# Panel loops written out for every engine, three gather and select buffers instead of two, gathers that read the kept row numbers

## The chip, the cores and the metric

The kernel runs on one core of a Trainium2 chip. The metric is the device time of one execution in microseconds (us); lower is better. Engines are named as the profile names them: PE is TensorE (PEld its weight loads), DVE is VectorE, ACT is ScalarE, POOL is GpSimd, SP is SyncE.

## The reference

Two graph layers over 4096 nodes with 128 features and a sparse adjacency matrix given as a dense 4096 x 4096 float32 array (67 MB), each followed by a residual and a layer norm:

```python
# layer 0: graph attention, 4 heads of 32 features
Wh = (x @ W0.T).reshape(n, 4, 32)
e = score_l[:, :, None] + score_r.T[None, :, :]
e = where(e >= 0, e, 0.2 * e); e = where(adj + I > 0, e, -inf)
out = elu(einsum('nhm,mhd->nhd', softmax(e, axis=2), Wh))
x = layernorm(x + out)
# layer 1: normalised graph convolution
A2 = adj + 2 * I; dis = rsqrt(sum(A2, axis=1))
x = layernorm(x + relu((A2 * dis[:, None] * dis[None, :]) @ x @ W1.T + b))
```

## The kernel before

The 4096 rows are cut into 8 panels (`PANELS`) of 4 tiles (`TILES`) of 128 rows. The kernel reads the whole adjacency once, in pass 1, finds the few neighbours of each row, and works on a list of edges from then on. The edge list of a panel has 9 chunks (`CHUNKS`) of 128 edges.

**Pass 1** is a software pipeline written by hand. Each engine runs its own list of turns, and semaphores tie them together. What happens to panel q:

- SP loads the panel's adjacency columns in 8 loads of 1 MB (`load`, L323) into a ring of 8 places. A load waits for its place (packed by PE) and for the load three before it.
- PE packs the bits into words (`pack`, L391), ACT copies the words to SBUF (`words`, L588).
- DVE `find` (L748 to L814) gets each row's neighbours and its degree; PE `firsts` adds up degrees; DVE `place` writes the spread masks (L839), with ACT's distances (L597); PE `hand_out` (L466 to L470) gives each edge its row's data; ACT copies them (L651); DVE `index` (L849 to L870) works out the row number to gather for each edge, writes it to `idx` for the gather and again to `all_idx`, kept for pass 2.
- POOL gathers the 9 chunks of table rows by indirect DMA (`gather`, L350) into `gathered`, and writes 4 of the 9 chunks of `select` (`choose`, L311, `SHARE`). DVE `slot` writes the other five, and `by_slot` (L882) from the gathered rows.
- PE `slots` (L435), DVE `greatest` (L899 to L927), PE `shifts` (L481), DVE `weigh` (L947), PE `add_up` (L493), DVE `attend` and `moment`, then ACT writes the scaled rows to memory and the residual to `hidden`.

A turn q of DVE holds find(q), attend and moment of panel q-3, greatest(q-2); then place(q) and weigh(q-2); then slot(q-1); then index(q). A turn t of PE holds slots(t-3), four packs of panel t, firsts(t-1), shifts(t-3), two packs, hand_out(t-1), two packs, add_up(t-3). The end of PE's turn t runs beside the end of DVE's turn t-1, and pack(t) is complete only after hand_out(t-1). In turns without packs PE runs some matmuls whose result is not used (`keep_warm`, L424).

`gathered` and `select` have two places, by the parity of the panel. So gather(q) waits for idx_ready(q) and for add_up(q-2):

```python
pool.wait_ge(idx_ready, q + 1)
wait(pool, att_summed, q - 1)
gather(table_rows, TAB, half, rows_gathered[half], None)
```

**Pass 2** gathers the scaled rows with the same indices. DVE copies `all_idx` of the panel back to `idx` (L1043) once the gather two panels back has landed, waits for the sum two panels back, and writes all 9 chunks of `select`. POOL gathers, PE adds (L551) and multiplies with the weights (L558), DVE and ACT finish the rows (L1055 to L1068, L678), and ACT stores them. POOL starts pass 2 when all scaled rows have landed.

**The loops.** `pipeline` writes out the first panels and the drain; the panels between run in a loop of the program on each engine, two turns in a body, with operand addresses and semaphore values computed from a register. For the passes of several stages the first 4 turns are written out (the loop runs turns 4 and 5, then 6 and 7), for POOL's and for PE's second pass the first 2. SP's loads of panels 1 to 7 are a loop with one panel in its body.

## Time and profile before

| what | value |
|---|---|
| median of 3 runs | 408.07 us (405.31 to 410.42) |
| profiled execution | 405.46 us, its span 403.7 us |
| mean granted TensorE clock | 0.705 |
| DVE busy | 244.2 us, 61% |
| PE busy | 220.3 us, 55% |
| POOL busy | 168.7 us, 42% |
| ACT busy | 118.5 us, 29% |
| chain that ended last | DMA 28%, DVE 21%, issue 14%, POOL 14%, PE 11% |

The span is what lies between the first and the last instruction of the profiled execution; the 1.8 us around it belong to its time. In the rows below, a line of a timeline has the start in us, the busy time in us, the engine, the line of the kernel, the operation, what it writes and reads, how many instructions were merged (x8), and in brackets the idle time of the engine ahead of it and what ended that.

### The profile page before, as it was taken

The numbers are of one execution on the slowest core, as the hardware profiler recorded it, in microseconds if no ns is written. First come the engines' busy times: TensorE is split into PE (matmuls) and PEld (weight loads), VectorE is DVE, ScalarE is ACT, GpSimd is POOL, SyncE is SP. The second block draws the span as 40 slices with busy tenths as digits, with TensorE's granted clock in tenths as the row PEclk, the third lists the DMA queues.
The fourth block names the chain that finished last, engine by engine and source line by source line (L and its number), as shares of the span: only waits on it lengthen the run. The fifth ranks groups of instructions, "written<-read, shape, count | busy, mean of one in ns | idle before, by whom it ended". The sixth has DMA issues, their size and how long they took to land.

```text
span 403.7 us, 8147 instructions
## 1 busy us (share of the span) xinstructions
PE 220.3 (55%) x2580; PEld 187.6 (46%) x2586; DVE 244.2 (61%) x1233; ACT 118.5 (29%) x349; POOL 168.7 (42%) x180
## 2 busy tenths in 40 slices
PE   7922123255591843906705718878058695868740
PEld 3922112255491843906705608555036573647530
DVE  2010734869889899897598897774814453555330
ACT  3610121040413513505214424413511332332302
POOL 0000004728138074281570481730077777777700
PEclk9975555555585685775855857978668889896965
DMA  6999999999999999999710110300012333323210
GB/s 180 396 426 412 395 413 414 395 420 412 424 414 411 417 413 377 384 417 397 257 35 0 48 41 28 81 9 26 27 45 54 77 81 80 72 55 80 78 34 30
DMA packets 22298, 88.34 MB, mean 219 GB/s; under 512 B 4082, under 2 KB 8691, under 8 KB 14068
## 3 DMA queue, kind: packets, MB, share of 16 engines
q1 hardware_dynamic: 11700, 71.73, 44.1%
q0 software_dynamic: 4608, 9.74, 9.5%
q10 hardware_dynamic: 5952, 6.42, 4.5%
q8 instruction: 16, 0.26, 0.3%
q14 instruction: 22, 0.18, 0.1%
HBM read 81.46 MB, written 6.42 MB: 218 GB/s over the span
## 4 chain that ended last, share of the span: by engine, by line
DMA 28%; DVE 21%; issue 14%; POOL 14%; PE 11%; ACT 4%; SPq 4%; DVEq 1%; POOLq 0%; ACTq 0%
DMA s_ring<-adj_cols 23%; POOL s_gathered L350 13%; DMA s_gathered<-scaled_rows,s_idx 5%; DVE s_where L752 3%; SPq L323 2%; PE s_ps_att L493 2%; DVE s_top L748 2%; PE s_ps_att L551 2%; DVE s_spread L839 1%; ACT s_words_sb L588 1%; PE s_ps_words L424 1%; PE s_ps_shift L481 1%; DVE s_stats L995 1%; PE s_ps_slot L435 1%; DVE s_att L977 1%
## 5 line engine op out<-in xcount | busy, mean ns | idle before, releaser
L350 POOL DMA_INDIRECT s_gathered<-table_rows,s_idx x72 | 71.8, 997 | 165.6 <-PE s_ps_att L493 73.5
L350 POOL DMA_INDIRECT s_gathered<-scaled_rows,s_idx x72 | 69.3, 963 | 48.9 <-DMA scaled_rows<-s_scaled 27.2
L391 PE MATMUL s_ps_words<-s_pack_w,s_ring 128*128 128x8 bf16 x1024 | 33.5, 173 | 52.3 <-DMA s_ring<-adj_cols 52.0
L391 PEld LDWEIGHTS s_ps_words<-s_pack_w,s_ring 128*128 128x128 bf16 x1024 | 30.6, 103 | 54.7 <-DMA s_ring<-adj_cols 54.1
L551 PE MATMUL s_ps_att<-s_select,s_gathered 128*128 128x256 f32 (+1 forms) x144 | 32.5, 376 | 19.1 <-DMA s_gathered<-scaled_rows,s_idx 19.0
L551 PEld LDWEIGHTS s_ps_att<-s_select,s_gathered 128*128 128x128 f32 x144 | 25.9, 206 | 27.8 <-DMA s_gathered<-scaled_rows,s_idx 24.8
L493 PE MATMUL s_ps_att<-s_gathered,s_select 128*128 128x132 f32 x240 | 38.3, 332 | 1.0 <-DVE s_gathered L947 1.0
L493 PEld LDWEIGHTS s_ps_att<-s_gathered,s_select 128*128 128x128 f32 x240 | 36.8, 242 | 2.0 <-DVE s_gathered L947 2.0
L435 PE MATMUL s_ps_slot<-s_by_slot,s_select 128*128 128x64 f32 x240 | 32.1, 299 | 2.6 <-POOL s_select L311 2.6
L748 DVE MAX8 s_top<-s_words_sb 128x8 f32<-128x128 f32 x64 | 13.2, 278 | 33.2 <-ACT s_words_sb L588 27.4
L435 PEld LDWEIGHTS s_ps_slot<-s_by_slot,s_select 128*128 128x128 f32 x240 | 31.6, 216 | 2.8 <-issue 2.8
L443 PE MATMUL s_ps_first<-s_degree_w,s_before_w 128*128 128x4 bf16 (+1 forms) x8 | 1.5, 182 | 56.4 <-DVE s_degree_w L814 56.4
L597 ACT ACTIVATE s_distance<-s_cst,s_off_middle 128x512 f16<-128x512 f32 (+1 forms) x32 | 20.2, 683 | 28.1 <-DVE s_off_middle L822 28.1
L311 POOL TENSOR_SCALAR s_select<-s_cst,s_edge_data 128x256 f32<-128x256 f32 (+1 forms) x32 | 27.4, 868 | 0.4
L443 PEld LDWEIGHTS s_ps_first<-s_degree_w,s_before_w 128*128 128x128 bf16 x8 | 0.8, 103 | 57.0 <-issue 41.0
L424 PE MATMUL s_ps_words<-s_row_data,s_ones_w 128*128 128x512 bf16 x94 | 26.6, 434 | 1.0 <-issue 0.9
L311 DVE TENSOR_SCALAR s_select<-s_cst,s_all_row 128x256 f32<-128x256 f32 (+1 forms) x72 | 19.7, 355 | 7.4 <-PE s_ps_att L551 7.4
L466 PE MATMUL s_ps_edge<-s_row_data,s_spread 128*128 128x22 bf16 (+1 forms) x120 | 12.2, 182 | 16.0 <-DVE s_spread L839 16.0
L588 ACT ACTIVATE s_words_sb<-s_ps_words 128x256 f32<-128x256 f32 x32 | 11.8, 383 | 29.9 <-PE s_ps_words L391 29.9
L1043 DVE COPY s_idx<-s_all_idx 128x9 int32<-128x9 int32 (+1 forms) x8 | 1.4, 173 | 30.2 <-DMA s_gathered<-scaled_rows,s_idx 30.2
L466 PEld LDWEIGHTS s_ps_edge<-s_row_data,s_spread 128*128 128x128 bf16 x120 | 10.5, 106 | 16.5 <-issue 11.1
L1055 DVE SCALAR_TENSOR_TENSOR s_att<-s_ps_shift,s_dis,s_bias_sb 128x128 f32<-128x128 f32 x32 | 9.0, 341 | 14.0 <-PE s_ps_shift L558 13.9
(153 smaller groups left out, 500.5 us busy)
## 6 DMA issues: line engine op xcount, KB each, us to landing
s_ring<-adj_cols SPq DMA_DIRECT2D x64, 1024.0 KB, 8.3
table_rows<-s_table ACTq DMA_DIRECT2D x4, 544.0 KB, 11.4
s_hidden<-x_cols SPq DMA_DIRECT2D x4, 512.0 KB, 6.0
scaled_rows<-s_scaled ACTq DMA_DIRECT2D x8, 256.0 KB, 2.3
out<-s_result ACTq DMA_DIRECT2D x8, 256.0 KB, 2.5
s_gathered<-table_rows,s_idx POOLq DMA_INDIRECT x72, 5.7
s_gathered<-scaled_rows,s_idx POOLq DMA_INDIRECT x72, 2.7
s_cst<-consts SPq DMA_DIRECT2D x1, 212.5 KB, 2.5
```

The lines of the kernel that those rows point to most:

```text
L311: eng.tensor_scalar(select[:, half, c, 0:hi - lo], cst[:, C_ROWS + lo:C_ROWS + hi], row, None, ALU.is_equal)\
L350: pool.indirect_dma_start(out=gathered[:, half, c, 0:width], out_offset=None, in_=source, in_offset=bass.IndirectOffsetOnAxis(ap=idx[:, ha ...
L391: ins = nc.tensor.matmul(ps_words[:, j, block:WORDS:BLOCKS], lhsT=values[:, b, j * P:(j + 1) * P, 1], rhs=pack_w[:], start=True, stop=True)
L424: nc.tensor.matmul(ps_words[:, 0:2, :].rearrange("p j w -> p (j w)"), lhsT=ones_w[:], rhs=row_data[:].rearrange("p t s -> p (t s)")[:, 0:B ...
L435: ins = nc.tensor.matmul(slot_out[:, j, :], lhsT=select_cols(half, c, j), rhs=by_slot[:, c, :, :].rearrange("p s h -> p (s h)"), start=(c ...
L466: nc.tensor.matmul(edge_out[:, c, :], lhsT=rows, rhs=row_data[:, t, 0:TAKEN], start=(j == TILES_OF[c][0]), stop=True, skip_group_check=True)
L493: ins = nc.tensor.matmul(att_out[:, j // 2, j % 2, :], lhsT=select_cols(half, c, j), rhs=gathered[:, half, c, 0:D + HEADS], start=(c == WI ...
L551: ins = nc.tensor.matmul(out_cols[:, cols], lhsT=gathered[:, half, c, 0:D], rhs=select[:, half, c, 0:len(TILES_OF[c]) * P], start=False, s ...
L588: nc.scalar.activation(words_sb[:, j, :], ps_words[:, j, :], ACT.Copy, accum_out=packed_sum[:, one(TILES * q + j)]).then_inc(words_summed, 1)
L597: nc.scalar.activation(distance[:, j, 0:(hi - lo) * P], cst[:, C_EDGES + lo * P:C_EDGES + hi * P], ACT.Abs, bias=off_middle[:, j:j + 1]).t ...
L748: mark(*(nc.vector.max(top[:, 0, j, 8 * s:8 * s + 8], w) for j, s, w in sides))
L752: mark(*(nc.vector.max_index(where[:, j, 8 * s:8 * s + 8], top[:, 0, j, 8 * s:8 * s + 8], w) for j, s, w in sides))
```

## The change

`pipeline` writes out all turns; SP's panel loop too. `gathered`, `select` and their semaphores get three places (`DEPTH`), taken by q % 3, and the waits on att_summed and agg_done reach back three panels. `idx` is gone: index writes `all_idx` at once, and both passes gather from it, so DVE's copies in pass 2, their semaphore and their waits are gone too. To make room, `hidden` and the transposed x (`x_t`) share the place of `x_sb`; SP waits for the last projection before it loads `x_sb`.

```diff
+DEPTH = 3
...
+        hidden = x_sb
+        x_t = x_sb[:].rearrange("p b d -> p (b d)")
...
-        idx = sb("idx", [P, 2, CHUNKS], I32)
-        gathered = sb("gathered", [P, 2, CHUNKS, TAB])
+        gathered = sb("gathered", [P, DEPTH, CHUNKS, TAB])
 
         line_sb = gathered[0:1, :, :, :].rearrange("o k c d -> o (k c d)")[:, 0:LINE]
 
-        select = sb("select", [P, 2, CHUNKS, SPAN * P])
+        select = sb("select", [P, DEPTH, CHUNKS, SPAN * P])
...
-        def pipeline(eng, turn, stages):
-
-
-
-            peeled = 4 if stages > 1 else 2
-            for q in range(peeled):
-                turn(q, q % 2, [k for k in range(stages) if q - k >= 0])
-            with eng.Fori(peeled // 2, PANELS // 2) as u:
-                for half in range(2):
-                    turn(2 * u + half, half, list(range(stages)))
-            for q in range(PANELS, PANELS + stages - 1):
-                turn(q, q % 2, [k for k in range(stages) if q - k < PANELS])
-
-        def choose(eng, half, c, row, done):
+        def pipeline(turn, stages):
+
+
+
+            for q in range(PANELS + stages - 1):
+                turn(q, q % 2, [k for k in range(stages) if 0 <= q - k < PANELS])
+
+        def choose(eng, q, c, row, done):
 
             lo, hi = TILES_OF[c][0] * P, (TILES_OF[c][-1] + 1) * P
-            eng.tensor_scalar(select[:, half, c, 0:hi - lo], cst[:, C_ROWS + lo:C_ROWS + hi], row, None, ALU.is_equal)\
+            eng.tensor_scalar(select[:, q % DEPTH, c, 0:hi - lo], cst[:, C_ROWS + lo:C_ROWS + hi], row, None, ALU.is_equal)\
                 .then_inc(done, 1)
...
+            sp.wait_ge(proj_done, BLOCKS)
             sp.dma_start(x_sb[:], x_rows.rearrange("(b p) d -> p b d", p=P)).then_inc(x_loaded, 16)
-            with sp.Fori(1, PANELS) as q:
+            for q in range(1, PANELS):
                 for k in range(LOADS):
                     load(q, k)
...
-            def gather(source, width, half, done, late, early=CHUNKS):
+            def gather(source, width, q, done, late, early=CHUNKS):
 
                 pool.sem_inc(pool_gate, 1)
                 for c in range(CHUNKS):
                     pool.indirect_dma_start(
-                        out=gathered[:, half, c, 0:width], out_offset=None, in_=source,
-                        in_offset=bass.IndirectOffsetOnAxis(ap=idx[:, half, c:c + 1], axis=0))\
-                        .then_inc(done if c < early else late, 16)
+                        out=gathered[:, q % DEPTH, c, 0:width], out_offset=None, in_=source,
+                        in_offset=bass.IndirectOffsetOnAxis(ap=all_idx[:, q, c:c + 1], axis=0))\
+                        .then_inc((done if c < early else late)[q % DEPTH], 16)
 
 
             pool.wait_ge(table_stored, 16 * PIECES)
@@ -358,23 +353,22 @@
             def turn(q, half, now):
 
                 pool.wait_ge(idx_ready, q + 1)
-                wait(pool, att_summed, q - 1)
-                gather(table_rows, TAB, half, rows_gathered[half], None)
+                wait(pool, att_summed, q + 1 - DEPTH)
+                gather(table_rows, TAB, q, rows_gathered, None)
                 for c in range(SHARE):
-                    choose(nc.gpsimd, half, c, edge_data[:, half, c, ROW:ROW + 1], share_ready)
-
-            pipeline(pool, turn, 1)
+                    choose(nc.gpsimd, q, c, edge_data[:, half, c, ROW:ROW + 1], share_ready)
+
+            pipeline(turn, 1)
 
             pool.wait_ge(att_summed, PANELS)
             for half in range(2):
                 pool.wait_ge(scaled_free[half], 16 + 16 * PANELS // 2)
 
             def turn(q, half, now):
-                pool.wait_ge(idx2_ready, q + 1)
-                wait(pool, agg_done, q - 1)
-                gather(scaled_rows, D, half, rows2_gathered[half], rows2_late[half], EARLY)
-
-            pipeline(pool, turn, 1)
+                wait(pool, agg_done, q + 1 - DEPTH)
+                gather(scaled_rows, D, q, rows2_gathered, rows2_late, EARLY)
+
+            pipeline(turn, 1)
...
-                pe.wait_ge(rows2_gathered[half], 8 * EARLY * (q - half) + 16 * EARLY)
+                pe.wait_ge(rows2_gathered[q % DEPTH], 16 * EARLY * (q // DEPTH + 1))
                 for c in range(CHUNKS):
                     if c == EARLY:
-                        pe.wait_ge(rows2_late[half], 8 * (CHUNKS - EARLY) * (q - half + 2))
+                        pe.wait_ge(rows2_late[q % DEPTH], 16 * (CHUNKS - EARLY) * (q // DEPTH + 1))
...
-                nc.vector.tensor_scalar(idx[:, half, :], edge_pos[:], -1.0, None, ALU.add).then_inc(idx_ready, 1)
-                mark(nc.vector.tensor_scalar(all_idx[:, one(q), :], edge_pos[:].unsqueeze(1), -1.0, None, ALU.add),
-                     nc.vector.tensor_copy(all_row[:, one(q), :], data[:, :, ROW].unsqueeze(1)))
+                nc.vector.tensor_scalar(all_idx[:, q, :], edge_pos[:], -1.0, None, ALU.add).then_inc(idx_ready, 1)
+                mark(nc.vector.tensor_copy(all_row[:, one(q), :], data[:, :, ROW].unsqueeze(1)))
...
-                    wait(dve, rows2_gathered[half], 8 * EARLY * (q - half))
-                    gated()
-                    wait(dve, rows2_late[half], 8 * (CHUNKS - EARLY) * (q - half))
-                    nc.vector.tensor_copy(idx[:, half:half + 1, :], all_idx[:, one(q), :]).then_inc(idx2_ready, 1)
-                    wait(dve, agg_done, q - 1)
+                    wait(dve, agg_done, q + 1 - DEPTH)
                     for c in range(CHUNKS):
-                        choose(nc.vector, half, c, all_row[:, one(q), c:c + 1], select2_ready)
+                        choose(nc.vector, q, c, all_row[:, q, c:c + 1], select2_ready)
```

## Rows read from the trace of the kernel before

**Rows 1.** The strip of 40 slices of 10.1 us: tenths of DMA busy time

```profile
DMA  6999999999999999999710110300012333323210
```

**Rows 2.** Timeline of DVE: the start of find for panels 3 to 7

```profile
112.07 1.65 DVE L748 MAX8 s_top<-s_words_sb 128x8 f32<-128x128 f32 x8 [1.66 <-ACT s_words_sb L588]
137.67 1.65 DVE L748 MAX8 s_top<-s_words_sb 128x8 f32<-128x128 f32 x8 [0.54 <-ACT s_words_sb L588]
164.44 1.65 DVE L748 MAX8 s_top<-s_words_sb 128x8 f32<-128x128 f32 x8 [0.38 <-ACT s_words_sb L588]
196.59 1.65 DVE L748 MAX8 s_top<-s_words_sb 128x8 f32<-128x128 f32 x8 [5.71 <-issue]
222.83 1.65 DVE L748 MAX8 s_top<-s_words_sb 128x8 f32<-128x128 f32 x8 [0.38 <-ACT s_words_sb L588]
```

**Rows 3.** Timeline of PE: the first half of pack(7)

```profile
197.84 1.75 PE L391 MATMUL s_ps_words<-s_pack_w,s_ring 128*128 128x8 bf16 x64
```

**Rows 4.** Timelines in pass 2: POOL's first and last gather, PE's sum(0)

```profile
292.89 1.53 POOL L350 DMA_INDIRECT s_gathered<-scaled_rows,s_idx  x1 [27.23 <-DMA scaled_rows<-s_scaled]
...
382.93 0.94 POOL L350 DMA_INDIRECT s_gathered<-scaled_rows,s_idx  x1 [0.30 <-issue]
...
307.01 1.14 PE L551 MATMUL s_ps_att<-s_select,s_gathered 128*128 128x256 f32 x6 [0.45 <-DMA s_gathered<-scaled_rows,s_idx]
```

**Rows 5.** Timelines of DVE and ACT: the last of turn 5, of words(6)

```profile
190.70 0.17 DVE L870 COPY s_all_row<-s_edge_data 128x9 f32 x1
...
190.96 0.22 ACT L588 ACTIVATION_READ_ACCUMULATOR s_words_sb<-s_ps_words  x1
```

**Rows 6.** Timeline of DVE: L789 of turn 3 and of turn 7

```profile
124.33 0.52 DVE L789 MAX8 s_keys<-s_all_keys 128x8 f32<-128x48 f32 x4
...
235.43 0.53 DVE L789 MAX8 s_keys<-s_all_keys 128x8 f32<-128x48 f32 x4
```

**Rows 7.** Timeline of PE: hand_out(6) and (7), first line and what follows

```profile
218.14 0.20 PE L466 MATMUL s_ps_edge<-s_row_data,s_spread 128*128 x1 [2.58 <-DVE s_spread L839]
...
219.97 1.00 PE L391 MATMUL s_ps_words<-s_pack_w,s_ring 128*128 128x8 bf16 x32
...
243.89 0.20 PE L466 MATMUL s_ps_edge<-s_row_data,s_spread 128*128 128x22 bf16 x1 [3.40 <-DVE s_spread L839]
...
245.12 4.80 PE L493 MATMUL s_ps_att<-s_gathered,s_select 128*128 128x132 f32 x30
```

**Rows 8.** Timelines of DVE and POOL: by_slot(6), index(7), gather(7)

```profile
244.94 0.74 DVE L882 TENSOR_TENSOR s_by_slot<-s_edge_mask,s_gathered 128x576 f32<-128x576 f32 x1
...
247.52 0.17 DVE L868 TENSOR_SCALAR s_idx<-s_edge_pos 128x9 int32<-128x9 f32 x1
...
250.71 1.03 POOL L350 DMA_INDIRECT s_gathered<-table_rows,s_idx  x1 [8.82 <-PE s_ps_att L493]
```

**Rows 9.** Timelines of PE and DVE: add_up(6), by_slot(7), slots(7), shift_parts(7), shifts(7)

```profile
259.66 3.64 PE L493 MATMUL s_ps_att<-s_gathered,s_select 128*128 128x132 f32 x30 [0.49 <-DVE s_gathered L947]
...
264.05 0.80 DVE L882 TENSOR_TENSOR s_by_slot<-s_edge_mask,s_gathered 128x576 f32<-128x576 f32 x1 [2.20 <-DMA s_gathered<-table_rows,s_idx]
...
265.91 4.71 PE L435 MATMUL s_ps_slot<-s_by_slot,s_select 128*128 128x64 f32 x30 [2.60 <-POOL s_select L311]
...
273.16 0.17 DVE L919 TENSOR_TENSOR s_shift_parts<-s_row_max,s_shift_parts 128x16 bf16<-128x16 f32 x1
...
275.63 0.89 PE L481 MATMUL s_ps_shift<-s_shift_parts,s_spread 128*128 128x4 bf16 x30
```

**Rows 10.** Stretches: length, busy us of PE, PEld, DVE, ACT, POOL, granted clock, DMA

```profile
256.00:258.00 2.00, 0.85 (x26) 0.62 (x25) 1.47 (x11) 0.35 (x2) 1.68 (x2) 1.00 0.31 70
...
268.00:270.00 2.00, 2.00 (x12) 2.00 (x11) 1.32 (x2) 0.55 (x1) 0.00 (x0) 0.51 0.00 0
```

**Rows 11.** Timelines of PE and SP: the last projections, the load of x_sb

```profile
20.80 0.40 PE L416 MATMUL s_ps_first<-s_proj_w,s_hidden 128*128 128x136 f32 x2
...
31.12 0.86 SPq L339 DMA_DIRECT2D s_x_sb<-x_rows  x1
```

More of the change, by code:

```diff
@@ L183, in sparse_path @@
         all_row = sb("all_row", [P, PANELS, CHUNKS])
-        hidden = sb("hidden", [P, BLOCKS, D])
-        x_t = hidden[:].rearrange("p b d -> p (b d)")
         words_sb = sb("words_sb", [P, TILES, WORDS])
@@ L269, in sparse_path @@
         edges_spread, edges_saved, idx_ready = sem("edges_spread"), sem("edges_saved"), sem("idx_ready")
-        rows_gathered = [sem(f"rows_gathered{i}") for i in range(2)]
+        rows_gathered = [sem(f"rows_gathered{i}") for i in range(DEPTH)]
         vec_slot, vec_max, vec_score, vec_weight = sem("vec_slot"), sem("vec_max"), sem("vec_score"), sem("vec_weight")
@@ L283, in sparse_path @@
         vec_flag, bad_ready, bad_summed, flag_set = sem("vec_flag"), sem("bad_ready"), sem("bad_summed"), sem("flag_set")
-        idx2_ready, select2_ready = sem("idx2_ready"), sem("select2_ready")
-        rows2_gathered = [sem(f"rows2_gathered{i}") for i in range(2)]
-        rows2_late = [sem(f"rows2_late{i}") for i in range(2)]
+        select2_ready = sem("select2_ready")
+        rows2_gathered = [sem(f"rows2_gathered{i}") for i in range(DEPTH)]
+        rows2_late = [sem(f"rows2_late{i}") for i in range(DEPTH)]
         now_ready, agg_done, agg_saved, lin_done = sem("now_ready"), sem("agg_done"), sem("agg_saved"), sem("lin_done")
@@ L449, in firsts, with select_cols @@
                 ins.then_inc(first_done, 1)
-            def select_cols(half, c, j):
+            def select_cols(q, c, j):
                 k = j - TILES_OF[c][0]
-                return select[:, half, c, k * P:(k + 1) * P]
+                return select[:, q % DEPTH, c, k * P:(k + 1) * P]
             def spread_cols(half, c, j):
@@ L528, in turn @@
                     add_up(q - 3, past)
-            pipeline(pe, turn, 4)
+            pipeline(turn, 4)
             pe.wait_ge(bad_ready, 1)
@@ L560, in turn @@
                 ins.then_inc(lin_done, 1)
-            pipeline(pe, turn, 1)
+            pipeline(turn, 1)
         @block.scalar
@@ L655, in _ @@
                 act.sem_inc(scaled_free[half], 16)
-            pipeline(act, turn, 5)
+            pipeline(turn, 5)
             for half in range(2):
@@ L687, in turn @@
                     nc.scalar.activation(agg_cols[:], agg_out[past], ACT.Copy).then_inc(agg_saved, 1)
-            pipeline(act, turn, 3)
+            pipeline(turn, 3)
             for half in range(2):
@@ L937, in weigh @@
                 dve.wait_ge(score_exp, q + 1)
-                mark(nc.vector.scalar_tensor_tensor(out=gathered[:, half, :, D:D + HEADS], in0=edge_p[:], scalar=FAR,
+                mark(nc.vector.scalar_tensor_tensor(out=gathered[:, q % DEPTH, :, D:D + HEADS], in0=edge_p[:], scalar=FAR,
                                                     in1=other[:].unsqueeze(2).to_broadcast([P, CHUNKS, HEADS]),
@@ L944, in weigh @@
                 settle()
-                rows = gathered[:, half, :, 0:D].rearrange("p c (h d) -> p c h d", h=HEADS)
+                rows = gathered[:, q % DEPTH, :, 0:D].rearrange("p c (h d) -> p c h d", h=HEADS)
                 for c in range(0, CHUNKS, BATCH):
@@ L1021, in turn @@
                 alternate(*([index(q, half)] if 0 in now else []))
-            pipeline(dve, turn, 4)
+            pipeline(turn, 4)
             mark, settle, link, taken = counter(dve, vec_flag, 0, 0)
@@ L1070, in turn @@
                     assert taken() == TWO, ("TWO", taken())
-            pipeline(dve, turn, 3)
+            pipeline(turn, 3)
             dve.wait_ge(flag_set, 1)
```

20 lines of the change are left out of this document (10 added, 10 removed).

## The prediction

> **What bounds the kernel now.** I read the 40-slice strip first, then the chain of waits, then each engine's timeline where the chain runs. The strip [rows 1] shows the DMA engines full for 20 slices (about 200 us), which invites the reading that the adjacency stream sets pass 1. It does so only at first. The chain hops along DMA pieces until panel 3's words arrive at 110 us; from there it is DVE work with short visits to PE and ACT. The starts of find for panels 3 to 7 [rows 2] say the same: the idle time ahead of them is 1.66, 0.54 and 0.38 us, so DVE is the engine that is awaited from find(3) on. DMA has run ahead by then: the 64 matmuls that pack the first half of panel 7 start at 197.84 with no idle ahead of them [rows 3], and DMA is nearly empty in slice 21 [rows 1].
>
> After find(7) the chain goes through three places: gather(7) at 250.71, the drained turns for panels 6 and 7 up to 289.9, and pass 2, which begins with its first gather at 292.89 and is a row of 72 gathers to 382.93, then 20.8 us from that last start to the end of the span.
>
> **Edit 1: pass 2 with three buffers and no index copy.** The first and the last of the 72 gathers start 90.04 us apart, 71 steps of 1.27 us [rows 4], although each is busy 0.94; the timeline has a gap of 0.30 after every one of them, whatever wait stands ahead. No wait for a buffer or an index ever opens a longer gap, since panel 0 is summed by 308.15 us [rows 4], while panel 2's first gather, the 19th, comes at about 292.89 + 18 x 1.27 = 315.8. So the third buffer, the dropped copies (8 of 0.17 us on DVE) and the waits that go with them are hidden by POOL's own pace: worth 0. The cover is complete: POOL would need a pace under 1.27 for any of it to show. A small cost: DVE now does three panels of selects at the start instead of two, 2.25 us more, beside the first gathers; the one gather that ran at the start of such a burst took 1.53 instead of 0.94 [rows 4]. I charge 0.3, between 0 and 0.6.
>
> **Edit 2: loops written out, the turn of the loop.** DVE ends turn 5 at 190.87; panel 6's words are complete at 191.18; find(6) starts at 196.59 after 5.71 idle that nothing in the profile releases [rows 2, 5]. This is just where DVE's loop closes (its body holds turns 4 and 5, then 6 and 7), and none of the other find starts has such a gap. I read it as the loop's jump back. It lies on the path: saving 196.59 - 191.18 = 5.4, less a normal hand-over, 5.3. The Trainium skill speaks on both sides. Its page Runtime: NRT & Kernel Launch, section Instruction fetch mechanics, says that a taken branch to code outside the fetched window waits for a fetch by DMA, while straight code is fetched ahead: by that rule the stop goes. Its page Advanced Engine Details and Errata, section Control Flow Timing, puts a compare-and-branch at about 0.11 us: by that alone the jump is not the stop, the saving is 0.1, and the stop may return; what that would give is the second rival below.
>
> **Edit 2, addresses held in registers.** Inside the loop the operands need register work. DVE: from find's start to L789 turn 3 (already written out) takes 12.26 us, turn 7 (in the loop) 12.60, the same instructions [rows 6]: 0.34; with the second half, which the rows don't show, I take 0.4. PE: hand_out takes 243.89 to 245.12 = 1.23 us where it is written out and 218.14 to 219.97 = 1.83 in the loop [rows 7], and the next find waits on it through pack and ACT: 0.6. Four turns of DVE (4 to 7) and four hand_outs (3 to 6) have this: 4 x 0.4 + 4 x 0.6 = 4.0. Bounds: 2.4, if only the PE part shows; and 5.9, if turns 4 to 6 (26.77, 26.89 to the ready words, 26.24) fall to 24.95, which is turn 3's 25.60 less 0.65, plus that 0.6 for turn 3 and 0.3 for turn 7 [rows 2, 5]. I take 4.0, since turn 7's 12.60 shows what registers alone do. The index step also loses one DVE instruction of 0.17, which stands behind the index: 0. Up to 110 us nothing here shows, because find(0) to find(3) wait for DMA.
>
> **Edit 3: three buffers in pass 1.** Gathers 2 to 7 of the table wait for add_up two panels back, and this wait holds POOL for 73.5 us in all. For the earlier panels it costs nothing: DVE's by_slot(6) at 244.94 has no idle ahead of it [rows 8]. Only the last counts. index(7) is done at 247.69, add_up(5) at 249.92, gather(7) starts 0.79 later at 250.71 [rows 7, 8]. With the third buffer it waits for the index alone and starts at 247.69 + 0.8 = 248.5: 2.2 us earlier. Its followers are late now: DVE's by_slot stood 2.20 idle for the rows, and slots(7) on PE 2.60 for the last of POOL's selects [rows 9]. After the change DVE is ready for by_slot 2.2 earlier with nothing to spare, and slots(7) starts at 263.7, just after add_up(6) ends at 263.3 [rows 9]. So 2.2 at least.
>
> A second part hangs on PE's clock. PE is idle from 263.3 to 265.9, then the granted clock falls from 1.00 to 0.51 (the level of 1.2 GHz) slots(7) takes 4.71 us, keep_warm(14) follows, and shifts(7) starts at 275.63, although DVE had shift_parts ready at 273.33 [rows 9, 10]. After the change PE idles 0.4 there; in 256 to 258 it was idle over 1 us with the clock at 1.00 throughout [rows 10]. If the clock stays up, slots(7) takes well under 4.71 and PE is no longer late: shifts(7) starts with shift_parts at 273.33 - 2.2 = 271.1 instead of 275.63, 4.5 earlier in all. I take 4.5; the low end is 2.2.
>
> **Other edits, nothing.** x_sb shares its place with hidden and the transposed x, so SP waits for the 32nd projection before it loads x_sb. The last projection ends at 21.2 us and SP comes to that load at 31.1 [rows 11]; the seven panels of loads queued behind it are not delayed. SP's loop itself costs 0.07 us of register work for each load of 2.4 us. PE, ACT and POOL show no stop where their loops close. In pass 1 gathers start about 3 us earlier in each turn and meet other DVE work; the single DVE instructions that are stretched from 0.17 to 0.5 or so now may move, 0 on balance, plus or minus 0.5 us for the whole.
>
> **Sum.** 5.3 + 4.0 + 4.5 - 0.3 = 13.5 us off the profiled execution: 405.46 (span 403.7 and 1.8 around it) to 392.0. That execution is near the fastest of the three timed (405.31 to 410.42, median 408.07, 2.6 above it). I put the new median half of that, 1.3, above the sum: **393.3**.
>
> **Rivals.**
> First, PE's clock falls in turn 8 all the same: 4.5 becomes 2.2, and the time is 395.6. For it: it did fall there once, to 0.51. Against it: the row of 256 to 258 [rows 10]. Chance 0.17.
>
> Second, the 5.3 us stop is no jump back, or moves elsewhere: DVE pays it once in straight code too. 393.3 + 5.3 = 398.6. For it: one instance, in a stretch with full DMA, and PE, ACT and POOL close their loops without a stop. Against it: DVE's straight code before 190 and after 248 has no such gap. Chance 0.15.
>
> Third, the other side: straight code costs more than it saves. DVE's code for turns 4 to 7 now has to be fetched once per turn while DMA is full; if each of these four turns stopped for 5.3 us on DVE, the path from find(4) on would grow by 21.2, to 392.0 + 21.2 = 413.2, and 414.5 with the offset. It is slower than before from the third stop (392.0 + 15.9 = 407.9 against 405.46). Against it: turns 0 to 5 are fetched for the first time now as well and show none. Chance 0.05.
>
> Fourth, the third buffer does nothing in turn 8, because POOL or PE turns out to be held by something else behind add_up(5): the 4.5 is gone, 397.8. Against it: the index row. Chance 0.08.
>
> The forecast has 0.55. The **range** goes from 389.5 (5.9 instead of 4.0 for the registers, and a median on the sum: 392.0 - 1.9, less the 0.5 of moved stretches) to 399.5 (the second rival with 2.4 for the registers would be 400.2; I stop a little short of it). It leaves out the third rival and the ends. What a measurement of this kernel can tell from no change is 2%, about 8 us: faster than 399.9 has 0.91, within 2% 0.07, slower than 416.2 has 0.02.
>
> **What would show it.** find(5) to find(6) on DVE about 26 us instead of 32.15, with no idle over 1 us; hand_out at 1.2 us for every panel; gather(7) starting 0.8 us after index(7); clock 1.00 under slots(7); shifts(7) directly after shift_parts; 72 gathers in pass 2 still over about 90 us, and pass 2 from its first gather to the end still 111 us. The prediction is wrong if a gap without a releaser turns up in DVE's written-out turns, or if find(4) and later wait for DMA again, or if pass 2 changes by more than 1 us.

## The result and the profile after

The changed kernel takes 390.27 us (median of 4 executions, 389.32 to 390.55) against 406.88 us for the kernel before, timed beside it (4 executions, 405.31 to 410.42). The ratio is 0.958, with a 95% interval of 0.951 to 0.965: faster. Timed again beside other kernels it gave 391.36 and 389.91 (0.964 and 0.965). The forecast was 393.3 with a range of 389.5 to 399.5. The profiled execution of the kernel after took 390.30 us with a span of 388.6, against 405.46 and 403.7 before: 15.16 us less, where the sum forecast 13.5. Its 7341 instructions are 806 fewer.

First the page of after: its span, the DMA strip (slices of 9.7 us) and two groups of gathers (busy us and mean ns, then the idle time before them and what ended most of it).

```profile
span 388.6 us, 7341 instructions
...
DMA  5999999999999999999941202200022332322211
...
L345 POOL DMA_INDIRECT s_gathered<-table_rows,s_all_idx x72 | 70.9, 984 | 150.8 <-DVE s_all_idx L862 120.9
L345 POOL DMA_INDIRECT s_gathered<-scaled_rows,s_all_idx x72 | 71.8, 997 | 48.2 <-DMA scaled_rows<-s_scaled 26.6
```

The strip has the shape of [rows 1]: nothing happened to the adjacency stream, and find(3) starts at 111.85, 0.22 us earlier than in [rows 2]. The table's gathers now name DVE's index as what ended most of their idle time, not add_up. Next the timeline of DVE in the kernel after, the starts of find(3) to find(7), to be laid beside [rows 2]:

```profile
111.85 1.65 DVE L742 MAX8 s_top<-s_words_sb 128x8 f32<-128x128 f32 x8 [1.58 <-ACT s_words_sb L582]
...
136.03 1.64 DVE L742 MAX8 s_top<-s_words_sb 128x8 f32<-128x128 f32 x8
...
160.74 1.65 DVE L742 MAX8 s_top<-s_words_sb 128x8 f32<-128x128 f32 x8
...
185.15 1.64 DVE L742 MAX8 s_top<-s_words_sb 128x8 f32<-128x128 f32 x8
...
209.50 1.65 DVE L742 MAX8 s_top<-s_words_sb 128x8 f32<-128x128 f32 x8
...
233.56 0.17 DVE L862 TENSOR_SCALAR s_all_idx<-s_edge_pos 128x9 int32<-128x9 f32 x1
```

The stop of 5.71 us is gone, and there is no bracket at all behind four of the five starts: DVE never waits for words again. The turns are 24.18, 24.71, 24.41 and 24.35 us, where [rows 2] have 25.60, 26.77, 32.15 and 26.24. From find(3) to index(7) it is 121.71 us instead of 135.45 (the index in [rows 8] minus the find in [rows 2]): 13.74 of the 15.1 us of span went here. Now the end of pass 1 in the kernel after, timelines of POOL, PE and DVE, beside [rows 8] and [rows 9]:

```profile
234.55 1.03 POOL L345 DMA_INDIRECT s_gathered<-table_rows,s_all_idx  x1 [9.79 <-DVE s_all_idx L862]
...
237.18 0.23 DVE L960 TENSOR_TENSOR s_quotient<-s_self_prob,s_ps_att 128x8 f32<-128x8 f32 x2 [2.78 <-PE s_ps_att L487]
...
250.09 0.74 DVE L875 TENSOR_TENSOR s_by_slot<-s_edge_mask,s_gathered 128x576 f32<-128x576 f32 x1
...
251.83 3.46 PE L429 MATMUL s_ps_slot<-s_by_slot,s_select 128*128 128x64 f32 x30
...
259.22 0.17 DVE L912 TENSOR_TENSOR s_shift_parts<-s_row_max,s_shift_parts 128x16 bf16<-128x16 f32 x1
259.45 0.90 PE L475 MATMUL s_ps_shift<-s_shift_parts,s_spread 128*128 128x4 bf16 x30 [1.14 <-DVE s_shift_parts L912]
...
276.60 3.90 POOL L345 DMA_INDIRECT s_gathered<-scaled_rows,s_all_idx  x1 [26.58 <-DMA scaled_rows<-s_scaled]
```

And the granted clock in two stretches of the kernel after (the columns of [rows 10]):

```profile
250.00:252.00 2.00, 2.00 (x20) 2.00 (x19) 1.88 (x7) 0.00 (x0) 0.02 (x1) 1.00 0.03 8
...
254.00:256.00 2.00, 2.00 (x17) 1.53 (x17) 1.26 (x2) 0.61 (x1) 0.00 (x0) 1.00 0.00 0
```

slots(7) now runs with the clock at 1.00 and takes 3.46 us, where [rows 9, 10] have 4.71 and 0.51. The way to pass 2 is best read with index(7) as zero:

| us after index(7) starts | before | after |
|---|---|---|
| gather(7) | 3.19 | 0.99 |
| by_slot(7), DVE | 16.53 | 16.53 |
| shift_parts(7), DVE | 25.64 | 25.66 |
| shifts(7), PE | 28.11 | 25.89 |
| first gather of pass 2 | 45.37 | 43.04 |

The gather starts 2.2 us earlier, yet DVE comes to by_slot(7) no earlier; the 2.3 us that this stretch gained came behind it, because PE was no longer late for shifts(7). In the kernel before DVE waited 2.20 us for the gathered rows there, now it doesn't wait. Its selects for panel 7, the instructions ahead of by_slot(7), are longer (first the kernel before, then the changed one):

```profile
260.52 1.33 DVE L311 TENSOR_SCALAR s_select<-s_cst,s_edge_data 128x256 f32<-128x256 f32 x5
```

```profile
248.24 1.94 DVE L305 TENSOR_SCALAR s_select<-s_cst,s_edge_data 128x256 f32<-128x256 f32 x5
```
 From its first gather to the end of the span pass 2 takes 112.0 us (388.6 - 276.6), before 110.8: 1.2 more. So -0.22 - 13.74 - 2.33 + 1.2 = -15.1.

### The profile page after: what moved, and what is told of

Same layout as the page of the kernel before. It is cut to its first block, busy times and chain, and to the rows that moved or that the text cites. A ratio compares the mean times of both kernels' runs of the same rounds, so it can differ in the third digit from the quotient of the medians.

```text
span 388.6 us, 7341 instructions
## 1 busy us (share of the span) xinstructions
PE 216.8 (56%) x2586; PEld 184.9 (48%) x2586; DVE 236.5 (61%) x1217; ACT 118.6 (31%) x349; POOL 170.4 (44%) x180
## 4 chain that ended last, share of the span: by engine, by line
DVE 31%; DMA 25%; POOL 18%; issue 9%; PE 7%; ACT 4%; SPq 4%; POOLq 0%; DVEq 0%; ACTq 0%
DMA s_ring<-adj_cols 24%; POOL s_gathered L345 18%; PE s_ps_att L487 4%; DVE s_where L746 3%; SPq L317 2%; DVE s_top L742 2%; DVE s_gathered L940 2%; DVE s_stats L988 2%; DVE s_att L965 2%; PE s_ps_shift L475 2%; DVE s_att_exp L980 1%; DVE s_spread L833 1%; DVE s_att L984 1%; DVE s_att L970 1%; ACT s_att_exp L623 1%
## 5 line engine op out<-in xcount | busy, mean ns | idle before, releaser
L345 POOL DMA_INDIRECT s_gathered<-table_rows,s_all_idx x72 | 70.9, 984 | 150.8 <-DVE s_all_idx L862 120.9
L345 POOL DMA_INDIRECT s_gathered<-scaled_rows,s_all_idx x72 | 71.8, 997 | 48.2 <-DMA scaled_rows<-s_scaled 26.6
L487 PE MATMUL s_ps_att<-s_gathered,s_select 128*128 128x132 f32 x240 | 42.8, 358 | 0.7 <-DVE s_gathered L940 0.7
L487 PEld LDWEIGHTS s_ps_att<-s_gathered,s_select 128*128 128x128 f32 x240 | 41.4, 268 | 2.0 <-DVE s_gathered L940 2.0
L429 PE MATMUL s_ps_slot<-s_by_slot,s_select 128*128 128x64 f32 x240 | 30.8, 292 | 0.0
L429 PEld LDWEIGHTS s_ps_slot<-s_by_slot,s_select 128*128 128x128 f32 x240 | 30.5, 209 | 0.0
L437 PE MATMUL s_ps_first<-s_degree_w,s_before_w 128*128 128x4 bf16 x8 | 1.5, 184 | 43.2 <-DVE s_degree_w L808 43.2
L418 PE MATMUL s_ps_words<-s_row_data,s_ones_w 128*128 128x512 bf16 x100 | 25.5, 402 | 0.0
L460 PE MATMUL s_ps_edge<-s_row_data,s_spread 128*128 128x22 bf16 x120 | 10.5, 181 | 15.1 <-DVE s_spread L833 15.1
L681 ACT ACTIVATE s_agg_cols<-s_ps_att 128x512 f32<-128x512 f32 x8 | 4.8, 597 | 40.6 <-PE s_ps_att L545 40.6
```

The source lines that it names most:

```text
L345: pool.indirect_dma_start(out=gathered[:, q % DEPTH, c, 0:width], out_offset=None, in_=source, in_offset=bass.IndirectOffsetOnAxis(ap=all_ ...
L418: nc.tensor.matmul(ps_words[:, 0:2, :].rearrange("p j w -> p (j w)"), lhsT=ones_w[:], rhs=row_data[:].rearrange("p t s -> p (t s)")[:, 0:B ...
L429: ins = nc.tensor.matmul(slot_out[:, j, :], lhsT=select_cols(q, c, j), rhs=by_slot[:, c, :, :].rearrange("p s h -> p (s h)"), start=(c == ...
L460: nc.tensor.matmul(edge_out[:, c, :], lhsT=rows, rhs=row_data[:, t, 0:TAKEN], start=(j == TILES_OF[c][0]), stop=True, skip_group_check=True)
L487: ins = nc.tensor.matmul(att_out[:, j // 2, j % 2, :], lhsT=select_cols(q, c, j), rhs=gathered[:, q % DEPTH, c, 0:D + HEADS], start=(c == ...
```

## Experiments

The experiments form three groups, each timed on one chip beside runs of the kernel before, whose medians there were 405.76, 406.59 and 406.31 us (11 runs each). A time has its lowest and highest run behind it in brackets, a ratio its 95% interval.

**DVE's loop alone written out.**

```
-            pipeline(dve, turn, 4)
+            written(turn, 4)
```

> The kernel before with one difference: DVE's turns of pass 1 are written out; its register work and its jump back are gone, the other engines keep their loops. Theory (the 5.7 us stop is DVE's jump back, and register operands cost DVE 0.4 us a turn): find(6) follows panel 6's words at once, find-to-index of turns 4 to 7 falls by about 0.4 us each, the start of pass 2 comes 5.3 + 1.6 = 6.9 us earlier, time about 7 us below the kernel before. Rival (a stop that straight code has too): a gap of 5 us or so without a releaser stays somewhere in DVE's turns 4 to 7, and the gain is 1.6 us.

Measured: 398.10 us (393.28 to 400.34), ratio 0.978 (0.970 to 0.985), 253 instructions fewer. In its profile, taken of the slowest of the four, find(6) comes at 190.59 with 0.55 idle ahead of it; find(3) to index(7) takes 128.19 instead of 135.45. The stop belongs to DVE's own loop: written out, DVE's straight code doesn't have it. The 7.3 us are the stop's 5.3 and about 2 more.

**DVE's loop kept, with a body of four turns that runs once.**

```
+            with eng.Fori(1, 2) as u:
+                for k in range(4):
+                    turn(4 * u + k, k % 2, list(range(stages)))
```

> The kernel before with DVE's loop of pass 1 changed to a body of four turns (4 to 7) that is run once: all register work stays, no jump back to an earlier turn is taken. Theory (jump back): the 5.7 us stop is gone, register cost stays, time 5.3 us below the kernel before. Rival (register work or the fetch of straight code makes the stop): it stays or moves, time as before.

Measured: 396.46 us (395.57 to 399.89), ratio 0.980 (0.974 to 0.987), find(3) to index(7) 128.05. DVE's timeline at find(6):

```profile
189.65 1.64 DVE L758 MAX8 s_top<-s_words_sb 128x8 f32<-128x128 f32 x8 [0.54 <-ACT s_words_sb L598]
```

The stop is gone here too. But the kernel has 7897 instructions, 3 more than the one before it: a loop of one round was built with constants, so no register work was left in it. It repeats the first experiment and doesn't part the jump from the registers.

**PE's loop alone written out.**

```
-            pipeline(pe, turn, 4)
+            written(turn, 4)
```

> The kernel before with PE's turns of pass 1 alone written out. Theory (hand_out with register operands costs 0.6 us of PE in each of panels 3 to 6, on the path to the next find): hand_out 1.2 us for all panels, index to follow its spread masks in 4.0 instead of 4.4 us, DVE's stop of 5.7 us unchanged, time 2.4 us below the kernel before (up to 3.4 if the whole 0.8 us by which the changed kernel hands over faster is PE's). Rival (the hand-over is bound by DVE's own register work): under 1 us.

Measured: 402.76 us (401.54 to 405.43, 8 runs), ratio 0.993 (0.989 to 0.996). DVE's timeline at find(6):

```profile
194.00 1.65 DVE L753 MAX8 s_top<-s_words_sb 128x8 f32<-128x128 f32 x8 [6.04 <-issue]
```

The stop stays, so it has nothing to do with PE. What PE's loop gives shows at two places of each turn: from the fourth spread to the index 4.02 us instead of 4.30 to 4.42, and from the index to the next find, where the stop doesn't stand, 0.44 to 0.49 instead of 0.78 to 0.86. find(3) to index(7) takes 132.57, 2.9 less.

**The changed kernel with two buffers.**

```
-DEPTH = 3
+DEPTH = 2
```

> The changed kernel with DEPTH = 2 instead of 3: everything written out, two places, gathers wait for the sum two panels back again. Theory (the third place pays only through gather(7), and costs in pass 2 by a longer burst of selects on DVE): gather(7) starts about 3 us later after its index (wait for add_up(5)) and the start of pass 2 comes 2 us later than in the changed kernel; the first gather of pass 2 takes about 1.5 instead of 3.9 us, which gives 2.4 back: time within 1 us of the changed kernel, 390 to 391. Rival A (the third place is worth its 4.5 us of the forecast): 394 to 395. Rival B (earlier gathers also keep POOL's writes off DVE's find, worth 0.5 to 0.8 us a turn): turns 4 to 6 are 0.5 to 0.8 us longer from find to the degree, time 392 to 394.

Measured: 395.69 us (394.59 to 396.56), ratio 0.976 (0.972 to 0.981), where the changed kernel has 0.958 to 0.965: the third buffer is worth 4 to 6 us by the medians. The two were not timed beside each other; by the ratios it is 4.5 to 7.6. The expectation that it is worth next to nothing is out. Timelines of POOL (gather(7), the first gather of pass 2) and DVE (index(7)) of this kernel:

```profile
239.22 1.03 POOL L345 DMA_INDIRECT s_gathered<-table_rows,s_all_idx  x1 [8.87 <-PE s_ps_att L487]
...
281.68 1.69 POOL L345 DMA_INDIRECT s_gathered<-scaled_rows,s_all_idx  x1 [28.07 <-DMA scaled_rows<-s_scaled]
...
235.72 0.17 DVE L862 TENSOR_SCALAR s_all_idx<-s_edge_pos 128x9 int32<-128x9 f32 x1
```

From index(7) to pass 2 it takes 45.96 us; the three executions of the changed kernel show 43.04, 43.35 and 42.58. That is 2.6 to 3.4 us more, over the 2.2 of the gather alone and under the forecast 4.5. Single executions scatter by as much, though: among the kernels with two buffers this stretch takes from 43.57 us (the second experiment) to 48.11 (the third), by the clock that PE gets: slots(7) takes 4.24 us in the one and 6.63 in the other. It is the medians above that carry the verdict. Slots(7) itself tells the kernels apart: with two buffers PE idles 2.17 to 2.96 us ahead of it and it takes 4.24 to 6.64 us in each of five profiles, while the three executions of the changed kernel have at most 1.07 of idle and 3.46 to 3.53. Unforeseen is a second part: find(3) to index(7) takes 124.13 instead of 121.71, 2.4 us that the forecast had put at 0. It sits between degree and the fourth spread: 4.8 us with two buffers (5.66 in turn 5) and 4.17 with three (4.52 in turn 4), over the five turns 3.7 us, of which the stretch from find to degree gives back 1.3 (15.6 instead of 15.8 in most turns). DVE's instructions there are stretched. Here are the same two in this kernel, then in the changed one, both from turn 6:

```profile
202.22 0.53 DVE L920 TENSOR_TENSOR s_row_max<-s_self_score,s_shift 128x16 f32<-128x16 f32 x1
...
204.48 0.59 DVE L833 TENSOR_SCALAR s_spread<-s_distance,s_degree 128x384 bf16<-128x384 f16 x1
```

```profile
201.04 0.17 DVE L920 TENSOR_TENSOR s_row_max<-s_self_score,s_shift 128x16 f32<-128x16 f32 x1
...
202.97 0.32 DVE L833 TENSOR_SCALAR s_spread<-s_distance,s_degree 128x384 bf16<-128x384 f16 x1
```

And POOL's selects, which follow the nine gathers, in the same order of kernels:

```profile
202.27 3.32 POOL L305 TENSOR_SCALAR s_select<-s_cst,s_edge_data 128x128 f32<-128x128 f32 x4
```

```profile
197.09 3.33 POOL L305 TENSOR_SCALAR s_select<-s_cst,s_edge_data 128x128 f32<-128x128 f32 x4
```

With two buffers the gathers start late and the selects fall on the spreads; with three they fall 3.8 us earlier in the turn, counted from its find, on other work. That asks for a test of its own.

**The changed kernel, POOL's selects moved back to the spreads.**

```
+                if 2 <= q < PANELS - 1:
+                    pool.wait_ge(counted, q + 2)
                 for c in range(SHARE):
```

> The changed kernel; POOL's four selects of panels 2 to 6 wait until DVE has counted the next panel's degrees, so that they stand beside place and weigh, about where they stood with two buffers. Theory (the third buffer shortened turns 3 to 7 because it moved POOL's writes away from DVE's instructions around place): degree to last spread mask 4.8 instead of 4.17 us, turns 0.4 to 0.6 us longer, gather(7) about 2 us later, time about 392.5. Rival (it was something else of the third buffer, such as the gathers themselves): turns as in the changed kernel, 390.5.

Measured: 390.58 us (389.36 to 391.14), ratio 0.962 (0.957 to 0.968), beside 389.91 for the changed kernel on the same chip. POOL's selects of turn 6 start at 201.30, and the stretch from degree to the fourth spread grows to 4.93 us, as foretold. But the part from find to degree shrinks from 15.8 to 15.3, so that find(3) to index(7) takes 122.87, 1.1 more than the 121.82 beside it. So where the selects fall moves the stretching about, and on balance explains about half of the 2.4 us: it makes the spreads longer by 3.4 us over the five turns, nearly the 3.7 of two buffers, but gives 2.3 back from find to degree, where two buffers give only 1.3. There the nine gathers differ: those of turn 6 start at 186.36 here and at 190.98 with two buffers. No run tests whether they are the cause of the rest.

**The changed kernel again, and with DVE's selects of pass 2 put off.** DVE's selects for panels 1 and 2 wait for the first six gathers of the panel before:

```
+                    if q in (1, 2):
+                        dve.wait_ge(rows2_gathered[(q - 1) % DEPTH], 16 * EARLY * ((q - 1) // DEPTH + 1))
```

> The changed kernel again, as the reference for the two kernels beside it: 390 us, first gather of pass 2 3.9 us long.

> The changed kernel; in pass 2 DVE writes the selects of panels 1 and 2 only after the first six gathers of the panel before have landed, so 9 selects instead of 27 stand at the start of pass 2. Theory (POOL's first gather is held until DVE's unbroken run of selects ends): the first gather takes about 1.0 instead of 3.9 us, all 72 come 2.9 us earlier, time 387.4; each of the two delayed runs of 9 may cost a gather 0.3. Rival (the first gather after a long idle of POOL is slow by itself, or the delay only moves to the later runs of selects): no gain, 390.

Measured: 391.36 us (389.24 to 391.95) for the changed kernel, 389.75 (388.56 to 393.70) with the selects put off; 1.6 us in the medians, within the scatter, where 2.9 was expected. DVE's burst of selects and the second gather in the changed kernel (its first gather stands above), then both in this one:

```profile
273.03 6.56 DVE L305 TENSOR_SCALAR s_select<-s_cst,s_all_row 128x128 f32<-128x128 f32 x27
...
280.80 0.94 POOL L345 DMA_INDIRECT s_gathered<-scaled_rows,s_all_idx  x1 [0.30 <-issue]
```

```profile
276.78 2.23 DVE L305 TENSOR_SCALAR s_select<-s_cst,s_all_row 128x128 f32<-128x128 f32 x9
...
280.36 1.03 POOL L345 DMA_INDIRECT s_gathered<-scaled_rows,s_all_idx  x1 [30.70 <-DMA scaled_rows<-s_scaled]
281.69 0.95 POOL L345 DMA_INDIRECT s_gathered<-scaled_rows,s_all_idx  x1 [0.30 <-issue]
```

In the changed kernel the first gather takes 3.90 us and ends at 280.50, 0.9 after the 27 selects (279.59). With selects put off it takes 1.03, and first to last start shrinks from 92.51 (369.11 is the last) to 90.77. The next two kernels, which have this edit too, show 1.03 again and 90.18 and 89.54, the other two executions of the changed kernel 3.89, 92.58 and 92.17. The gather is held by the burst, and not slow because POOL had been idle: here it had been idle for 30.70 us. In the kernel before the 18 selects end at 293.84 and the gather of 1.53 us [rows 4] at 294.42, 0.6 behind them: what counts is how long the burst goes on once the gather has begun. The Trainium skill, page SBUF — State Buffer, section SBUF: two separate sides, has a rule for this: a transfer issued from GpSimd can't have its descriptors written while VectorE runs an operation in a mode of two ports and so holds the pair that the two engines share. The gather that ends 0.9 us behind the burst agrees with it, though no row shows the ports or that these selects run in such a mode.

**Also more work for PE ahead of add_up(5).** The same kernel with eight more keep_warm matmuls in turn 8:

```
+                    if q == PANELS:
+                        pe.wait_ge(words_summed, TILES * PANELS)
+                        keep_warm(8)
```

> The kernel of the late selects, and in turn 8 PE runs eight matmuls whose result is not used in its idle time between shifts(5) and hand_out(7). Theory (add_up(5) takes 5.98 us at the lower clock and DVE waits 2.78 us for it): granted clock 1.00 under add_up(5), which takes about 3.7 us, DVE's attend(5) starts 2 us earlier, time 385.5. Rival (the filler delays hand_out and index(7), or gather(7) and POOL's selects are late next, so that the gain is eaten): 387 to 388.

Measured: 389.34 us (384.52 to 390.49), ratio 0.957 (0.950 to 0.965), the lowest median of all, though its interval overlaps that of the changed kernel beside it (391.36); 385.5 was expected. First what it was to repair, two stretches of the changed kernel (length, busy us of PE, PEld, DVE, ACT and POOL, then the granted clock and DMA), with add_up(5) in its PE timeline:

```profile
222.00:224.00 2.00, 0.00 (x0) 0.00 (x0) 1.97 (x20) 0.00 (x0) 2.00 (x4) 0.50 0.18 35
...
234.00:236.00 2.00, 2.00 (x11) 2.00 (x11) 0.41 (x1) 1.26 (x4) 1.14 (x2) 0.50 0.34 131
```

```profile
231.17 5.98 PE L487 MATMUL s_ps_att<-s_gathered,s_select 128*128 128x132 f32 x30
```

PE had been idle for 8.89 us up to 225.6; the granted clock is 0.50 (1.2 GHz) from 220 to 236, for all of add_up(5) but its last 1.2 us. Its timeline with the eight matmuls, and DVE's by_slot(7):

```profile
227.00 3.26 PE L418 MATMUL s_ps_words<-s_row_data,s_ones_w 128*128 128x512 bf16 x8
...
231.57 3.62 PE L487 MATMUL s_ps_att<-s_gathered,s_select 128*128 128x132 f32 x30
...
250.25 3.53 PE L429 MATMUL s_ps_slot<-s_by_slot,s_select 128*128 128x64 f32 x30 [1.43 <-DVE s_by_slot L878]
...
260.79 5.16 PE L487 MATMUL s_ps_att<-s_gathered,s_select 128*128 128x132 f32 x30 [0.49 <-DVE s_gathered L943]
```

```profile
249.28 0.83 DVE L878 TENSOR_TENSOR s_by_slot<-s_edge_mask,s_gathered 128x576 f32<-128x576 f32 x1 [1.05 <-DMA s_gathered<-table_rows,s_all_idx]
```

add_up(5) falls from 5.98 to 3.62 us. But now by_slot(7) waits 1.05 us for the rows of gather(7): it comes 15.24 us after index(7) instead of 16.53, and of that 1.3 nothing is left at pass 2 (43.15 after index(7), against 43.04 and 43.35), since add_up(7), at a granted clock of 0.63 and 0.52 in 260 to 264, then took 5.16 us.

**And twenty instead of fourteen in turns 9 and 10**, to hold the clock for add_up(7):

```
-                        keep_warm(14)
+                        keep_warm(20)
```

> The kernel of the late selects and the filler in turn 8, with 20 instead of 14 unused matmuls in turns 9 and 10. Theory (PE's idle 1.4 to 1.7 us ahead of shifts lets the clock fall under add_up(6) or add_up(7), which then takes 5.2 to 6.6 us): add_up(7) 3.64 us in each run, spread of the runs smaller, median 387.5 to 388. Rival (the filler itself makes shifts late when the clock is down): 389 to 390.

> The changed kernel once more, as the reference on this chip: 390 to 391.5 us.

Measured: 390.46 us (388.68 to 391.07), and 389.91 (389.57 to 394.86) for the changed kernel beside it: no gain. Add_up(7) took 3.64 us as expected, but slots(7) and the twenty matmuls themselves ran for the most part at the lower clock (0.50 from 252 to 260), and shifts(7), wanted at 258.9, came only behind them. PE's timeline:

```profile
250.35 6.03 PE L429 MATMUL s_ps_slot<-s_by_slot,s_select 128*128 128x64 f32 x30 [1.85 <-POOL s_select L305]
256.17 7.00 PE L418 MATMUL s_ps_words<-s_row_data,s_ones_w 128*128 128x512 bf16 x20
263.01 0.89 PE L475 MATMUL s_ps_shift<-s_shift_parts,s_spread 128*128 128x4 bf16 x30
```

**What a jump back costs.** Loops of two rounds that write one column at a time, ahead of pass 1 and again behind pass 2, with 16 and with 600 instructions in the body; the rest of the kernel is unchanged.

```
+            for n in (16, 600):
...
+                with dve.Fori(1, 3) as u:
+                    dve.wait_ge(done, n * (u - 1) + 1)
+                    for i in range(n):
+                        nc.vector.memset(cells[:, i:i + 1], 0.0).then_inc(done, 1)
```

> The changed kernel with loops added that only write zeros to unused cells, two rounds each: on DVE ahead of find(0), while DMA is full, a body of 16 instructions and one of 600; the same two behind pass 2, while DMA is nearly empty. The time is longer by some 100 us and says nothing; read is the gap between the last write of round 1 and the first of round 2. Theory (a jump back costs a fetch of code when the body is long, and DVE waits for that fetch behind the kernel's own transfers): no gap above 0.5 us for the body of 16 at either place, about 5 us for the body of 600 while DMA is full, 1 to 3 us while it is empty. Rival (the stop in the kernel before was no jump): no gap above 0.5 us anywhere.

This kernel ran once and took 463.93 us, which says nothing. DVE's timeline with DMA full. The first two lines are the two rounds of 16; then come rows of the 600, x128 being 128 instructions on end, and the second round begins at 56.10:

```profile
24.02 0.48 DVE L1023 MEMSET s_scaled<- 128x1 f32 x16
24.88 0.48 DVE L1023 MEMSET s_scaled<- 128x1 f32 x16 [0.37 <-DVE s_scaled L1023]
...
31.29 3.64 DVE L1023 MEMSET s_scaled<- 128x1 f32 x128 [1.32 <-issue]
36.95 3.63 DVE L1023 MEMSET s_scaled<- 128x1 f32 x128 [2.02 <-issue]
...
56.10 0.26 DVE L1023 MEMSET s_scaled<- 128x1 f32 x8 [6.66 <-issue]
...
60.82 3.63 DVE L1023 MEMSET s_scaled<- 128x1 f32 x128 [4.46 <-issue]
```

The same behind pass 2, with DMA nearly empty:

```profile
414.34 0.49 DVE L1078 MEMSET s_words_sb<- 128x1 f32 x16 [0.36 <-DVE s_words_sb L1078]
...
420.10 3.63 DVE L1078 MEMSET s_words_sb<- 128x1 f32 x128 [0.32 <-issue]
...
436.74 0.66 DVE L1078 MEMSET s_words_sb<- 128x1 f32 x22 [2.90 <-issue]
438.98 3.07 DVE L1078 MEMSET s_words_sb<- 128x1 f32 x108 [1.58 <-issue]
```

A jump back over 16 instructions costs at most 0.37 us, its wait included, whatever DMA does. One over 600 costs 6.66 with DMA full and 2.90 with DMA nearly empty, and a second stop of 4.46 or 1.58 follows. The kernel's 5.71 us lies between. So it is the length of the body that makes the stop, and the load on DMA that sets its size, by one instance of each. In the kernel before, no second stop follows find(6).

That the stop is a fetch of code can be seen in the profile, which counts the packets of DMA queues called instruction. First the stop of the kernel before (190.88 to 196.59), then that of the loop of 600 with DMA nearly empty (433.84 to 436.74), packets and MB:

```profile
q14 instruction: 2, 0.02, 0.7%
```

```profile
q14 instruction: 1, 0.01, 1.0%
```

The two packets come at 194.4 and 196.2, the second 0.4 us ahead of find(6). With DVE's turns written out (the first and second experiments) no such packet comes from 188 to 193, around find(6). Over the whole execution this queue has 22 packets before, 18 in those two and 44 here, where DVE has some 2500 instructions more; behind pass 2 it moves one for every 128 instructions. That it is DVE's queue is read from these counts.

PE's loop is another matter. Its body of turns 4 and 5 has 534 matmuls and as many weight loads, and it closes at 194.6 without a stop; no run here says why.

## Why the prediction was right, step by step

**The bound** was read right: nearly all of the gain lies between find(3) and index(7), where DVE is awaited.

**The stop, 5.3: shown.** It goes when DVE's loop goes and stays when only PE's goes, and a long loop by itself makes such a stop. The second rival (the stop comes in straight code too, 398.6) is out for this kernel. The cause, a fetch of code, shows in the packets of the instruction queue inside the stop and in the two loop lengths. The rule of the Trainium skill on the side of the change, page Runtime: NRT & Kernel Launch, section Instruction fetch mechanics, was that a branch out of the fetched window waits for a fetch; the 0.37, 2.90 and 6.66 us agree with it. The 0.11 us of Advanced Engine Details and Errata, section Control Flow Timing, is not the whole price of a jump: the kernel's own cost 5.71.

**Registers, 4.0: too small, 6.0.** Built as straight code alone, DVE's turns give 7.4 us between find(3) and index(7) (135.45 - 128.05 of the second experiment), 2.1 beyond the stop, where 1.6 was forecast; PE gives 2.9 where 2.4 was. Together 5.0. With all loops written and two buffers it is 135.45 - 124.13 = 11.3, so 6.0 beyond the stop. Of the last 1.0 about 0.3 is the index instruction that was dropped, put at 0 in the forecast: DVE's next instruction starts 0.16 us after index(7), and 0.23 in the first experiment, which has both; the rest belongs to the loops of ACT, POOL and SP or to the mixture, which no run parts. The reading of [rows 6] holds: from find to L789 turns 4 to 7 take 12.60 to 13.10 us before, and 12.23 to 12.28 in the second experiment, 1.9 less over the four turns. In the changed kernel the same stretch is 12.36 to 12.63 again, in turn 3 as in turn 7. That is not registers: with two buffers and everything written out it is 12.27, and with three and POOL's selects moved 12.23 to 12.25. The 0.6 a turn for PE was sound too: the two places of the third experiment give 2.4 us in seven gains of 0.3 to 0.4. The stop took 0.3 of that back by being longer (6.04), and the other 0.8 of the 2.9 lies between find and the fourth spread. A small slip changes little: the 26.89 us to the ready words is 26.74 by [rows 2, 5], so the upper bound of 5.9 is 5.8.

**Third buffer ahead of index(7), 0: wrong, 2.4.** The step that said "For the earlier panels it costs nothing" looked for waits and found none. The cost had no wait in it: it stood in the lengths of DVE's own instructions, which move with POOL's: its selects on the spreads cost 3.4 us over five turns, and off them 2.3 elsewhere. The "0 on balance, plus or minus 0.5 us" for moved stretches was the mis-sized term; half of its 2.4 is explained by the placement of the selects.

**Gather(7) and the clock, 4.5: half of it came, 2.3.** gather(7) starts directly after index(7), slots(7) has the clock at 1.00 and shifts(7) follows shift_parts by 0.23 us, all as forecast. Yet the two gains don't add up. The step that failed is "DVE is ready for by_slot 2.2 earlier": it was ready 14.33 us after index(7) before (264.05 less the 2.20 of waiting), and is at 16.53 now. Between the two DVE waits for add_up(5), which starts 2.4 us ahead of index(7) in both kernels but takes 5.98 us at the lower clock instead of the 4.80 of [rows 7]; that is 1.2 of the 2.2. The other 1.0 lies in the lengths of DVE's instructions, 0.5 of it in the five selects shown above and 0.2 in weigh(6). They now run beside POOL's four selects (245.89 to 250.02), which before came behind them (from 261.77); that POOL stretches them is argued from this. Part of the 1.2 is scatter: add_up(5) takes 4.80 to 5.89 us in the five profiles with two buffers and 5.69 to 6.18 in the three of the changed kernel. In result this is the first rival's sum (2.2) by another road: the low clock of turn 8 lay under add_up(5), which starts ahead of gather(7), and not under slots(7), where the rival had it. The experiment with eight more matmuls shows what would have been late next: the rows of gather(7), 1.05 us. The fourth rival, that the third buffer does nothing, is out.

**Pass 2, -0.3: too small, -1.2.** The cover was complete as argued: no gap opened. But the longer burst costs more than the one instance of [rows 4] told: 27 selects hold the first gather for 3.90 us, where 18 held it for 1.53; the 2.25 us of selects that were added came on top in full, and not with 0.3. First to last start is 92.51 instead of 90.04. From there to the end it is 19.5 instead of 20.8, which gives 1.3 back and was not traced. What was put down as a sign of being wrong, a pass 2 that changes by more than 1 us, came true.

**Third rival** (straight code stops in each turn): the largest gap without a releaser in DVE's written-out turns is 0.26 us. But the loops of 28 ns instructions do show that straight code can stop, 1.3 to 2.0 us for every 128 of them with DMA full. So the rival's mechanism exists; that the longer instructions of this kernel, 0.17 us and more for most, give the fetch its time is argued, not shown.

The number owes something to luck, since the errors partly cancel: +2.0 (6.0 for 4.0), +2.4, -2.2 and -0.9 (1.2 for 0.3), with +0.2 at the start, make +1.5, which is the 1.6 us between 13.5 and 15.1 but for rounding. The rest of the 3.0 between 393.3 and 390.27 is the offset of 1.3 for the median, which the new executions, all within 1.3 us of each other, didn't need.

## What to carry to other kernels

A loop on VectorE whose body is some hundreds of instructions can cost several us at the jump back while DMA is full (5.71 here, 6.66 with 600), so write it out where VectorE is the awaited engine; the stop shows as idle time without a releaser at the place where the loop closes. Before a wait's end is booked as a gain, follow the same engine to the next thing it waits for, at the clock it will then have: here 2.2 us of an earlier gather vanished behind a slower sum on PE and longer VectorE instructions. And a buffer more or less moves GpSimd's work onto other VectorE instructions; look at their lengths, not only at waits, and keep long bursts of VectorE away from the first transfer that GpSimd issues.

## What the runs showed of the hardware that was not expected

- Straight code isn't free of fetch stops: 28 ns instructions pause every 128 of them, by 0.32 us with DMA nearly empty and by 1.31 to 2.02 us with DMA full. After the jump back over 600 instructions a second stop follows (1.58 and 4.46 us). The profile's instruction queue moves one packet for every 128 of them.
- A loop with one round is built as straight code with constants (7897 instructions against 7894).
- The same 30 matmuls of add_up take from 3.62 us with the clock at 1.00 to 5.98 with it at 0.50 for most of the time, and once 6.58; the time from index(7) to pass 2 was 42.6 to 43.4 us in three executions of one kernel and 46.9 in one of the kernel with late selects.
- DVE instructions of 0.17 us take 0.53 beside POOL's selects.
